# All ten small-table fields of the first step by one-hot products, and the Gram of the first tile one unit later

### Which function is being tuned?

```python
e = jnp.stack([tbl_0[ids[:, 0]], ..., tbl_25[ids[:, 25]]], axis=1)   # (2048, 26, 128)
combined = jnp.concatenate([e, r_dense_x[:, None, :]], axis=1)       # (2048, 27, 128)
interact = jnp.einsum('bfd,bgd->bfg', combined, combined)
z = interact[:, _TRIU_I, _TRIU_J]                                    # 351 pairs
h = jnp.concatenate([z, r_dense_x], axis=1)
h = jnp.maximum(h @ W_top1 + b_top1, 0.0)                            # 479 -> 512
h = jnp.maximum(h @ W_top2 + b_top2, 0.0)                            # 512 -> 256
y = h @ W_top3
```

### Which lines change?

The fifth quad of tiles 0 and 1 is gone: the last two fields of step 0 become unit (0, 4), placed seventh in FIRST_ORDER, which now has ten units. TensorE does quads (1, 0), (1, 1) and (1, 2) earlier, the Gram of tile 0 behind eight units, the Gram of tile 1 behind nine, and unit (1, 4) last. ScalarE and VectorE follow that order, chunks 8 and 9 come earlier in theirs. The last tile keeps its quads of three and one.

```diff
--- before.py
+++ after.py
@@ -44,15 +44,11 @@
 assert NOH % UNIT == 0 and OH_P * KT == OH_ROWS and OH_P <= P and NG % QF == 0
 
 PIECES = ((0, OH_P // 16 * 16), (OH_P // 16 * 16, OH_P))
-
-FIRST_UNITS = 4
-FIRST_NQ = NQ + 1
 RING = 8
-assert UNIT * (UNITS - FIRST_UNITS) <= QF
-
-FIRST_ORDER = ((0, 0), (1, 0), (0, 1), (0, 2), (1, 1), (0, 3), (1, 2), (1, 3), (1, 4))
-
-FIRST_PLACES = (3, 4, 5, 0, 1, 2, 3, 4, 5)
+
+FIRST_ORDER = ((0, 0), (1, 0), (0, 1), (0, 2), (1, 1), (0, 3), (0, 4), (1, 2), (1, 3), (1, 4))
+
+FIRST_PLACES = (2, 3, 4, 5, 0, 1, 2, 3, 4, 5)
 
 AHEAD = 4
 
@@ -78,9 +74,7 @@
 def quads_of(tile):
 
     quads = [(1 + QF * k, QF) for k in range(NQ)]
-    if tile < 2:
-        quads.append((NV + UNIT * FIRST_UNITS, UNIT * (UNITS - FIRST_UNITS)))
-    elif tile == TILES - 1:
+    if tile == TILES - 1:
         quads[-1:] = [(NG - QF + 1, QF - 1), (NG, 1)]
     return quads
 
@@ -284,7 +278,7 @@
                     f = SLOT_OF[quad_slot(tile, k) + i]
                     nc.gpsimd.indirect_dma_start(
                         out=rows[m % RING][:, i, :], out_offset=None,
-                        in_=gathered[GATHERED.index(f)] if f in GATHERED else oh_tables[OH_FIELDS.index(f)],
+                        in_=gathered[GATHERED.index(f)],
                         in_offset=bass.IndirectOffsetOnAxis(ap=idx[:, m, i:i + 1], axis=0),
                     ).then_inc(rows_in[m % RING], 16)
 
@@ -352,13 +346,13 @@
                 a = STEP * (STEPS - 1) + TILE * u
                 sp.dma_start(out.rearrange("b o -> o b")[:, a:a + TILE], y_sb[HALF_P * u:HALF_P * u + 1, :]).then_inc(y_out, 16)
 
-            sp.dma_start(idx[:, 0:FIRST_NQ, :], ids_g[:, 0:FIRST_NQ, :]).then_inc(idx_in[0], 16)
+            sp.dma_start(idx[:, 0:NQ, :], ids_g[:, 0:NQ, :]).then_inc(idx_in[0], 16)
             for n in range(AHEAD):
                 load_chunk(n)
             load_ids(*FIRST_ORDER[4])
             load_ids(*FIRST_ORDER[5])
             load_chunk(4)
-            sp.dma_start(idx[:, FIRST_NQ:, :], ids_g[:, FIRST_NQ:, :]).then_inc(idx_in[1], 16)
+            sp.dma_start(idx[:, NQ:, :], ids_g[:, NQ:, :]).then_inc(idx_in[1], 16)
             load_x(0)
             load_chunk(5)
             load_chunk(6)
@@ -368,6 +362,7 @@
             load_chunk(8)
             load_ids(*FIRST_ORDER[8])
             load_chunk(9)
+            load_ids(*FIRST_ORDER[9])
             for dst, src in ((b1_sb, b1), (b2_sb, b2), (w3_sb, w3)):
                 sp.dma_start(dst[:], src).then_inc(small_in, 16)
             load_x(1)
@@ -512,24 +507,24 @@
             chunk(7)
             make(0, 3)
             keep_unit(1, 1)
+            keep_quad(1, 0)
+            chunk(8)
+            make(0, 4)
+            keep_unit(0, 3)
+            keep_quad(1, 1)
+            chunk(9)
             make(1, 2)
-            keep_unit(0, 3)
-            keep_quad(0, 4)
-            chunk(8)
-            keep_quad(1, 0)
+            keep_unit(0, 4)
+            keep_quad(1, 2)
             make(1, 3)
             keep_unit(1, 2)
             keep_gram(0)
-            chunk(9)
-            keep_quad(1, 1)
+            keep_quad(1, 3)
             make(1, 4)
             keep_unit(1, 3)
-            keep_quad(1, 2)
+            keep_gram(1)
             make(2, 0)
             keep_unit(1, 4)
-            keep_quad(1, 3)
-            keep_quad(1, 4)
-            keep_gram(1)
             act.wait_ge(small_in, 48)
             for t in range(1, STEPS - 1):
                 a, b = 2 * t, 2 * t + 1
@@ -676,21 +671,21 @@
             makes_of(5, 0, 3)
             chunk(7)
             makes_of(5, 3, DVE_FILLS)
-            makes_of(6, 0, DVE_FILLS)
-            makes_of(7, 0, 2)
+            chunk(8)
+            makes_of(6, 0, 3)
+            chunk(9)
+            makes_of(6, 3, DVE_FILLS)
+            makes_of(7, 0, DVE_FILLS)
+            makes_of(8, 0, 2)
             keep_bank(0, 0)
-            makes_of(7, 2, 4)
+            makes_of(8, 2, 4)
             keep_bank(0, 2)
-            chunk(8)
-            makes_of(7, 4, DVE_FILLS)
-            makes_of(8, 0, 2)
-            chunk(9)
-            makes_of(8, 2, DVE_FILLS)
-            makes(2, 0, 3)
+            makes_of(8, 4, DVE_FILLS)
+            makes_of(9, 0, 4)
             keep_bank(1, 0)
-            makes(2, 3, 5)
+            makes_of(9, 4, DVE_FILLS)
             keep_bank(1, 2)
-            makes(2, 5, BUFS)
+            makes(2, 0, BUFS)
             for t in range(1, STEPS - 1):
                 a, b = 2 * t, 2 * t + 1
                 makes(t + 1, BUFS, 4 * FILLS)
@@ -867,18 +862,17 @@
             unit(0, 2)
             quad(0, 3)
             unit(1, 1)
+            quad(1, 0)
             unit(0, 3)
-            quad(0, 4)
-            quad(1, 0)
+            quad(1, 1)
+            unit(0, 4)
+            quad(1, 2)
             unit(1, 2)
             products(0)
-            quad(1, 1)
+            quad(1, 3)
             unit(1, 3)
-            quad(1, 2)
+            products(1)
             unit(1, 4)
-            quad(1, 3)
-            quad(1, 4)
-            products(1)
             pe.wait_ge(small_in, 48)
             for t in range(1, STEPS - 1):
                 a, b = 2 * t, 2 * t + 1
```

### What did one profiled run look like?

One profiled execution on the slowest core, in us unless ns is written; L12 is line 12 of the kernel. 1 busy time (PEld: TensorE's weight loads), 2 busy tenths in 40 slices (PEclk: granted clock), 3 DMA queues, 4 the chain that ended last, 5 costly groups with the idle time before them and its releaser, 6 DMA issues.

```text
span 356.6 us, 9630 instructions
## 1 busy us (share of the span) xinstructions
PE 331.5 (93%) x4052; PEld 311.2 (87%) x4052; DVE 224.8 (63%) x345; ACT 152.7 (43%) x268; POOL 250.9 (70%) x267
## 2 busy tenths in 40 slices
PE   0977998899999999999999999999999998969986
PEld 0977998898999999998999999998999988958875
DVE  5899977961759657793959847793868924200010
ACT  5599876682633323333333333323423233231422
POOL 5777777777777777777777777777777777777300
PEclk9999999999999999999999999999999999969999
DMA  7999226742434435352344325342343324323220
GB/s 179 255 247 223 81 81 199 229 120 56 122 101 125 98 87 128 97 135 58 111 113 121 103 66 139 95 120 87 105 118 105 76 57 135 106 77 107 50 74 1
DMA packets 31458, 40.89 MB, mean 115 GB/s; under 512 B 16912, under 2 KB 23904, under 8 KB 31415
## 3 DMA queue, kind: packets, MB, share of 16 engines
q1 hardware_dynamic: 22259, 22.45, 23.5%
q0 software_dynamic: 8320, 17.06, 18.4%
q10 hardware_dynamic: 835, 0.77, 0.9%
HBM read 32.88 MB, written 7.36 MB: 113 GB/s over the span
## 4 chain that ended last, share of the span: by engine, by line
PE 79%; POOL 8%; DMA 5%; issue 3%; DVE 2%; ACT 1%; ACTq 0%; SPq 0%; DVEq 0%
PE ps_o L730 35%; PE ps_g L775 15%; PE ps_l L799 10%; POOL rows L285 8%; PE ps_t L760 7%; PE ps_l L825 6%; PE ps_l L801 3%; DMA rows<-tbl,idx 3%; PE ps_l L845 1%; DVE onehot L612 1%; DMA idx<-ids_g 1%; DMA turn<-gram 1%; ACT emb L442 1%; PE ps_l L836 1%; DMA z<-turn 1%
## 5 line engine op out<-in xcount | busy, mean ns | idle before, releaser
L285 POOL DMA_INDIRECT rows<-tbl,idx x260 | 250.0, 962 | 81.7 <-issue 77.2
L612 DVE TENSOR_SCALAR onehot<-ids_b,row_of 125x513 fp32r<-125x513 int16 x284 | 188.7, 740 | 13.9 <-PE ps_o L730 11.2
L730 PE MATMUL ps_o<-onehot,tab 125*128 125x256 f32 x1216 | 153.5, 284 | 1.7 <-DVE onehot L612 1.2
L730 PEld LDWEIGHTS ps_o<-onehot,tab 125*128 125x128 f32 x1216 | 146.3, 188 | 2.4 <-DVE onehot L612 1.4
L630 DVE COPY gram<-ps_g 128x432 f32<-128x432 f32 x32 | 19.4, 607 | 89.4 <-PE ps_g L775 82.1
L775 PEld LDWEIGHTS ps_g<-emb 128*54 128x54 f32 x2048 | 55.9, 134 | 9.5 <-ACT emb L442 4.7
L435 ACT COPY emb<-ps_o 128x512 f32<-128x512 f32 x39 | 31.1, 797 | 75.9 <-PE ps_o L730 75.7
L775 PE MATMUL ps_g<-emb 128*54 128x54 f32 x2048 | 59.6, 218 | 3.6 <-ACT emb L442 3.6
L760 PE MATMUL ps_t<-ident,rows 128*128 128x128 f32 x260 | 39.1, 279 | 6.5 <-DMA rows<-tbl,idx 6.2
L442 ACT COPY emb<-ps_t 128x512 f32<-128x512 f32 (+2 forms) x67 | 43.3, 668 | 3.9 <-PE ps_t L760 3.5
L799 PE MATMUL ps_l<-z,w_sb 117*128 117x256 f32 x168 | 41.0, 379 | 0.0
(11 more groups left out here) (32 smaller groups left out, 89.8 us busy)
## 6 DMA issues: line engine op xcount, KB each, us to landing
turn<-gram SPq DMA_DIRECT2D x62, 91.1 KB
ids_b<-ids_oh SPq DMA_DIRECT2D x35, 129.0 KB, 10.7
stage<-tbl SPq DMA_DIRECT2D x10, 448.0 KB
rows<-tbl,idx POOLq DMA_INDIRECT x260
z<-turn SPq DMA_DIRECT2D x64, 40.5 KB
turn<-gram SPq DMA_DIRECT2D x62, 21.1 KB
xs<-x SPq DMA_DIRECT2D x8, 128.0 KB, 2.3
z<-turn SPq DMA_DIRECT2D x45, 4.5 KB
```

The lines of the kernel that those rows point to most:

```text
L285: nc.gpsimd.indirect_dma_start(out=rows[m % RING][:, i, :], out_offset=None, in_=gathered[GATHERED.index(f)] if f in GATHERED else oh_tabl ...
L612: nc.vector.tensor_scalar(onehot[n % BUFS][0:OH_P, 0:FILL].rearrange("p (a b) -> p a b", a=RUNS), ids_b[0:OH_P, ids_at(t, o), :, 0:RUN], r ...
L730: last = nc.tensor.matmul(ps_o[n % 2][:, j, :], tab[0:OH_P, UNIT * o + j, part, h, :], onehot[m % BUFS][0:OH_P, STEP * j:STEP * (j + 1)], ...
```

### How long did it take before?

| what | value |
|---|---|
| median of 3 runs | 357.88 us (357.6 to 358.05) |
| the profiled execution | 358.43 us, span 356.6 us |
| TensorE matmul busy | 331.5 us, 93% |
| VectorE / ScalarE / GpSimd busy | 224.8 / 152.7 / 250.9 us |
| a unit's 32 matmuls in the chain of waits (L730 x32) | 3.77 to 3.80 us for most |
| a quad's copy by ScalarE (L442), mean | 668 ns |
| granted TensorE clock, mean | 0.989 |

### What happened to the run time?

New time over old: 1.0146, so slower.

The median is 363.39 us after the change (10 runs) against 357.82 us before (10 runs). The ratio is 1.0146, with a 95% interval of 1.0118 to 1.0174: slower by about 5.2 us. One of the ten executions after the change was a slow one, 846.86 us, and the ratio leaves it out; the other nine lie between 361.06 and 365.35 us. The profiled execution took 363.26 us, with a span of 361.4 us (356.6 before).

What follows compares the result with a forecast made beforehand. TensorE sets the pace from about 70 to 293 us, with GpSimd's gathers beside it, meeting only near the end; +4.2 - 1.4 - 2.5 = +0.3 us gave 358.2 us, range 355.6 to 361.4 us.

Steps and rivals of the forecast that it cites:

- the sum: Whole kernel: +4.2 us at the start, -1.4 and -2.5 us near the end, in sum +0.3 us.
- The stall: TensorE ahead of new unit (0, 4), waiting for table chunk 9: about 3.1 us idle.
- the stall's price: What the wait for chunk 9 at unit (0, 4) adds to TensorE's lateness: 3.1 us.
- a lower clock only near the end: Around tile 14: short waits still bring the clock down, 2.5 us stay lost, time 360.7 us; slower overall had chance 0.40.
- the packed stretch: TensorE's gapless work from about 70 to 293 us, entered 3.3 + 3.1 - 2.2 = 4.2 us later.
- The two stalls that were to go: TensorE's waits ahead of the Gram of tile 1, 1.07 us, and for a fill of unit (2, 0), 1.17 us, should go.
- a hidden stall: Start, unit (0, 4): were the wait on chunk 9 hidden after all, the time would be near 355 us.
- The give-back at tile 14: Near the end: 1.4 us won on waiting for quad (14, 3)'s rows, 2.5 us if the clock holds.
- the gathers' 5 us: GpSimd loses four gathers, 4 x 1.25 = 5.0 us, so the rows of quad (14, 3) come 5 us earlier.
- TensorE's 4.2 us: TensorE reaches the packed stretch, and later quad (14, 3), 4.2 us later.

### Why was the prediction wrong?

**The outcome and its main cause.** The prediction was 358.2 us, no change that can be told, with a range up to 361.4 us; measured were 363.39 us, against 357.82 us before. The kernel got slower because the last table chunk is converted too late for the unit that was added. ScalarE had the cast of chunk 9 in its order behind two copies that themselves wait for TensorE, while TensorE's next work needs that chunk. TensorE stood still for 3.16 us and then ran more than half of the unit (32 matmuls that fetch two table fields) at half its clock, 5.40 us for the usual 4.03 us. With that one cast and its subtraction moved up, and all else as in the change, the kernel took 358.24 us, a ratio of 0.9997 to the kernel before instead of 1.0146.

**Where the sum and the profile part.** The forecast was a TensorE 4.2 us late at the start, 3.9 us given back near the end, and so 0.3 us in all. In the profile TensorE was 5.06 us late at the start, lost 1.45 us more by the first layer 1 and 0.46 us from there to the Gram of tile 13, got 4.37 us back at tile 14, and lost 2.20 us behind the Gram of tile 15: 4.80 us in all. The stall itself was in the sum. What the sum put at nothing were three things: the clock behind the stall (about 1.4 us), a wait ahead of layer 1 of the first step (1.41 us) and the end (2.2 us).

**The stall: right.** The forecast was 3.1 us, from a copy of 0.8, a copy of 0.67, a cast of 1.05 and a subtraction of 1.22 us, less the quad's 0.5 us. The links measured 0.78, 0.65, 1.05 and 1.22 us, and the wait 3.16 us. What made this readable was that every engine works through its own order: a cast that has long had its data still stands behind a copy that has to wait. The Trainium skill, "PSUM — Partial Sum Buffer", section "Engine vs sequencer instructions", says that the queues of ScalarE, VectorE and GpSimd are strictly first in, first out. The trace agrees: the cast of chunk 9 began at 43.09 us, right behind the two copies, and in the variant where it stood behind the cast of chunk 8 both casts were done by 40.93 us.

**The step that failed: the stall's price.** The sum charged for the stall its idle time alone. In the profile of the changed kernel the granted clock fell to 0.50 at about 45.2 us, 0.3 us before TensorE resumed, and stayed there until about 48.5 us, and the unit took about 1.4 us longer than usual. Two variants that kept this stall had the unit at 5.32 and 6.78 us. The prediction looked for a lower clock only near the end, as the way in which it could come out slower, not at the stall that it had worked out itself. The Trainium skill, "TensorE: Matmul & The Clock Gate", section "What's actually happening", says that the array's clock is gated by its recent activity and knows two levels, 1.2 and 2.4 GHz. By that rule the trace agrees: 0.50 is the lower one, and the clock fell during an idle stretch. But the length of the idle stretch does not decide it alone: with the same 3.16 us of idle time put ahead of unit (1, 4) in the kernel before, the granted clock stayed at 1.00 in the profile and the unit took 4.25 us, its usual time there. In both kernels TensorE had waited over 1 us for rows three times between 20 and 34 us. What differs is the work between those waits and the stall: 9.3 us without a gap in the changed kernel, 20.9 us in the other. That this is the reason, and not the moment at which the stall falls, is a guess.

The mean granted clocks of the single executions point the same way. Of eleven executions of the changed kernel (two profiled ones counted in, the 846.86 us one left out) ten had 0.981 to 0.991 and one 0.995; of ten with the conversion moved up six had 1.000 and four 0.995. The profile that is read here, with two stretches at the lower clock, had 0.991, and seven of the eleven lie below it, so most executions spent more time at the lower clock than it shows, and moving the conversion removed nearly all of that. Where it lay in the executions without a profile is not known.

**Smaller terms at the start.** The forecast was a TensorE 4.2 us later at the packed stretch. It was 5.06 us later at quad (2, 1). Beside the 1.4 us of low clock there were 0.62 us inside the Gram of tile 1, which had to wait until the Gram of tile 0 was stored, since the two now stand close together. The two stalls that were to go, 1.07 and 1.17 us, did go. A little over 1 us fell away in small amounts that were not forecast, among them a pause of 0.38 us ahead of unit (0, 3).

**The wait ahead of layer 1: not in the sum at all.** Layer 1 of step 0 needs both Grams through DRAM, and it began 1.41 us after TensorE was free. This made the lateness 6.51 us. The Gram of tile 0 came 8.65 us later (55.06 for 46.41 us); SyncE's queue fetches its `z` first and loads the weights behind that, so the weights were under way from 67.3 to 77.5 us, together with the stores of the second Gram. These took 11.2 us from the first issue to the last landing, and 5.6 us in the kernel before, where the weights had landed by 65.9 us. The last of `z` landed at 85.55 us and layer 1 began at 85.64 us. Sending the second Gram's stores out ahead of the weights left the time at 363.26 us: then the fetch of `z` ran beside the weights and took 10.0 us for 4.7. This wait does not depend on the late conversion. With the conversion moved up it was 1.62 us, and it is one reason why that kernel took 358.24 us and not the 355 us that the prediction gave for a hidden stall.

**The give-back at tile 14: right in kind and size, but one cause was enough.** In the kernel before, TensorE waits 1.77 us for rows that GpSimd gathers and then runs a Gram at the lower clock. The forecast was that 3.9 us of this go, from 1.4 us of waiting for rows and 2.5 us of low clock. TensorE's lateness fell from 6.97 to 2.60 us there: 4.4 us. The kernel before with the four gathers left out, and two fields of two tiles thus without their rows, took 354.02 us for 358.04, so the 4 us are real. But in the changed kernel TensorE's lateness alone is enough for them: with four gathers put back it was no slower (361.2 us, ratio 1.0116 within 1.0056 to 1.0176, against 1.0146), and the kernel before with only the late cast, all gathers in place, was 2.5 us late at the start and ended at a ratio of 1.0028. The prediction named the gathers' 5 us and TensorE's 4.2 us together. It counted the gain once, so the sum did not suffer, but either alone removes the wait.

**The end: 2.2 us that stay unexplained.** The profile of the changed kernel loses another 2.2 us behind the Gram of tile 15: 0.6 us more of waiting for the last `z`, and slow products of layer 1 (1.87 and 2.77 us for 1.60 and 1.50), with the granted clock down to 0.50. The wait ahead of them was 2.2 to 2.3 us in the changed kernel and in three of its variants, and 1.5 to 1.65 us in the kernel before and in its two variants. The products were slow in the profile of the changed kernel and in that with the stores moved, and at full speed in the other five, two of which had the longer wait. No experiment shows why the wait is longer or when the clock falls there.

### What carries over to other kernels?

When work moves up in the order of one engine, follow what it needs through the orders of the engines that make it: the data of the moved unit was there, and the cast that it needed stood behind a copy of work that TensorE had just done. Charge a stall of TensorE of some microseconds more than its idle time, and give that as the range's upper side, since the clock behind it may or may not fall. Where a big load sits in a queue behind something that the change makes later, ask which transfers it will now run beside. And where two engines meet only near the end, making one faster and making the other late each remove the wait: count it once, and only the first makes the kernel faster.

### What did the runs show of the hardware?

An idle time of 3.2 to 3.3 us of TensorE was followed by the lower clock in one place (5.40, 5.32 and 6.78 us in three profiles for a group of 32 matmuls that takes 4.03 us elsewhere) and by the full clock in another (3.16 us of idle time, 4.25 us in one profile). In the kernel before, a shorter wait of 1.77 us between thin groups of transposes was followed by 5.65 us for a Gram of 3.60 us.

The transfers of a Gram through DRAM took about twice as long where they ran beside the 1.47 MB of weights: the stores 11.2 us for 5.6 us in one order, the fetch of `z` 10.0 us for 4.7 us in another.
